# A fused attention and expert kernel: each product with v issued two steps behind its scores and ahead of the next scores

## The chip, the cores and the metric

One core of one Trainium2 chip runs the whole program. The metric is the device time of one execution in microseconds (us). Five engines work side by side: TensorE (PE in the profile, its weight loads PEld), VectorE (DVE), ScalarE (ACT), GpSimd (POOL) and SyncE (SP), which issues DMAs. Each runs its own list of instructions in order, and they meet through semaphores.

## The reference

Input x is 8 batches of 1024 tokens of 128 features. Per batch there is a modulation (shift, scale, gate) computed from a small conditioning vector.

```python
h = layernorm(x) * (1 + ca) + sa
x = x + ga * attn(h)          # layer norm, q: 8 heads of 64, one shared k and v of 64
h = layernorm(x) * (1 + cb) + sb
x = x + gb * ffn(h)           # each token goes to the one of 8 experts with the largest logit
# attn: q, k = l2norm(q) * 4, l2norm(k) * 4
#       out = softmax(q @ k.T) @ v, then @ Wout, then a layer norm
# ffn:  square(relu(h @ fc[e])) @ proj[e]
```

## The kernel before

The work on attention is cut into *turns*. A turn M (`macro` in the code) belongs to one tile of 128 tokens of one batch: `M = b * TB + m`, with eight tiles (`TB`) in a batch, so 64 turns, and a few more at the end. A turn has eight *steps* s = 0 to 7; step number `X = M * NS + s` runs from 0 to 511. One step is one piece of attention: one head, 512 query rows (half a batch, `HALF`) and 256 keys. Four steps (`jj` = 0 to 3) cover the 1024 keys of a head and half; a turn therefore finishes two heads of one half.

A step passes through the engines like this.

- *Scores* (TensorE, `scores`, L1151): four matmuls of 512 columns write keys times queries into one of two buffers in PSUM, `ps_s`. The scores are issued `LOOK` = 2 steps ahead. They wait for the exponential that last read the buffer.
- *Exponential* (ScalarE, `exp_scores`, L643): `probs`, 1024 elements per partition, f32, a ring of four (`RING`). It waits for its scores and for the product that last read the ring slot (`s_pv`).
- *Rest* (VectorE, L1012): `rest` is `probs` less its upper 16 bits, as bf16, so that the product can be done as two bf16 products.
- *Product with v* (TensorE, L1333 and L1336): sixteen matmuls of 129 columns, eight with the upper half of `probs` and eight with `rest`, accumulated over four steps in `ps_o`. It waits for `s_rest`. The first product of a head (`jj` = 0) also waits for `s_ocp`, since it overwrites `ps_o`.
- *After a head*, in steps 1 and 5: ScalarE copies `ps_o` to `o_raw` (L689), VectorE takes a reciprocal `o_rin` (L1020), GpSimd adds and scales (L496, L502).

The same steps carry the *extras*, which prepare later tiles and finish earlier ones. Those of TensorE are:

- step 0: the q and k/v projections of tile M + 8 (L1161, L1163), of `hT_a` that ScalarE copied in step 6 (L604)
- step 1: the output projection of tile M - 5 (L1257, eight short matmuls) and the transposition of `pay`, the second normalised tile, of tile M - 6 (L1266); it waits for VectorE's L1026 of step 0
- step 3: the router's logits (L1269), and in every fourth turn (m mod 4 = 2) the ranking of tokens among the experts (L1274 to L1280)
- step 5: transposition of the attention output of tile M - 4 (L1301)
- step 6: transposition of `h_a` of tile M + 9 (L1157); it waits for VectorE's L777 of step 4

VectorE's list in a turn begins each step with `rest` of that step and then has its extras: at step 0 `pay` (L1026), at step 1 `o_rin`, norms of q and k, at step 4 in turns with m mod 4 = 2 the places of the rows (L1042 to L1053), then `h_a` (L777), at step 5 the low parts of q and v, at step 7 in turns with m mod 4 = 1 the choice of the expert (L1094 to L1106).

The order is written out by hand: every engine's function `macro` lists its instructions step by step. TensorE's step before is: extras, then `scores` of step X + 2, then the product of step X - 1. After the turns of attention comes the part of the experts, in blocks of 128 rows (`expert_turn`: `turn_rows` L1201, `up` L1213 and L1215, `down` L1225), which begins inside the last turns (`tail_turns`) and runs to the end.

Of the kernel before, what the change touches and what calls it, by code (L numbers as in the profile page):

```python
# [16 lines left out]
SCALE = 16.0  # L17
LOOK = 2
RING = 4
BR = 8  # L20
UP_AHEAD = 2
T_AHEAD = 3
# [3 lines left out]
def build(nc, x, norm_g, wq, wkv, wout, out_g, router, fc, proj, c, wmod, out):  # L26
# [5 lines left out]
    TB = N // P  # L32
    NT = NB * TB
# [6 lines left out]
    NS = 8  # L40
# [8 lines left out]
    J1 = 4 * (EARLY_G + 1) - E  # L49
    NBLK = NT + E - 1 + (-(NT + E - 1)) % BR  # L50
    W = 3 * D + 4
# [6 lines left out]
    with ExitStack() as ctx:  # L58
        def sb(name, shape, dt=F32):
            return ctx.enter_context(nc.sbuf_tensor(name, shape, dt))  # L60
# [4 lines left out]
        def sem(name):  # L65
            return ctx.enter_context(nc.semaphore(name))
# [40 lines left out]

        probs = sb("probs", [P, RING, 2 * HALF])
        rest = sb("rest", [P, RING, 2 * HALF], BF16)
        o_raw = sb("o_raw", [P, 2, HT, VC])  # L110
# [53 lines left out]
        tri_n = free[:, 2 * E * J1:2 * E * J1 + E * E].rearrange("p (e f) -> p e f", e=E)  # L164
        b_in = q_T[:].rearrange("p a c h n -> p (a c h n)").bitcast(F32)[:, 0:BR * W].rearrange("p (k w) -> p k w", k=BR)
        free = probs[:].rearrange("p r n -> p (r n)")
# [40 lines left out]
        s_rest = sem("rest_ready")  # L207
# [56 lines left out]
        f_fill = sem("blocks_filled")  # L264
        f_ld = [sem(f"block_loaded_{k}") for k in range(BR)]
        f_T = sem("block_transposed")
# [10 lines left out]
        def wait(eng, s, v):  # L277

            if not isinstance(v, int) or v > 0:
                eng.wait_ge(s, v)  # L280

        def known(v, lo, hi):

            return not isinstance(v, int) or lo <= v < hi
# [30 lines left out]
        def top(ap):  # L315

            return ap.bitcast(BF16).rearrange("p (n two) -> p n two", two=2)[:, :, 1]
# [20 lines left out]
        def tail_turns(M, s):  # L338

            if not isinstance(M, int) or M < NT:  # L340
                return ()
            if M == NT:
                return {1: (-3, -2), 4: (-1,), 6: (0,)}.get(s, ())
            return {n: (3 * (M - NT) - 2 + k,) for k, n in enumerate((2, 4, 6))}.get(s, ())
# [20 lines left out]
        def _(sp):  # L365
# [35 lines left out]
            def load(j):  # L401

                k = j % BR
                wait(sp, f_yf, j + 1 - BR)
                base = sp.value_load(row_tab[0:1, j:j + 1], min_val=0, max_val=E * CAP)
# [183 lines left out]
        def _(act):  # L589
# [49 lines left out]
            def exp_scores(X, k):  # L639

                wait(act, s_scores, X + LOOK + 1)
                wait(act, s_pv, X + LOOK - RING + 1)
                a.activation(probs[:, k % RING, :], ps_s[:, k % 2, :, :].rearrange("p k n -> p (k n)"),  # L643
                             ACT.Exp).then_inc(s_exp, 1)
# [87 lines left out]
        def _(dve):  # L732
# [251 lines left out]
            def finish(j):  # L984

                k = j % BR
                wait(dve, f_sc[j % 4], 16 * (j // 4))
# [11 lines left out]
            def macro(b, par, m):  # L999
# [6 lines left out]
                for s in range(NS):  # L1006
                    X = M * NS + s
                    if known(X, 0, NT * NS):
                        wait(dve, s_exp, X + 1)
                        wait(dve, s_pv, X - RING + 1)  # L1010
                        pr = probs[:, s % RING, :]
                        v.tensor_tensor(rest[:, s % RING, :], pr, top(pr), ALU.subtract).then_inc(s_rest, 1)  # L1012
# [107 lines left out]
        def _(pe):  # L1120
# [13 lines left out]
            def scores(b, par, m, s):  # L1134

                X = (b * TB + m) * NS + s
                s2 = s + LOOK
                m2 = m + s2 // NS
                s2 %= NS
                bo, m2 = m2 // TB, m2 % TB  # L1140
                half, h, jj = m2 // 4, 2 * (m2 % 4) + s2 // 4, s2 % 4
                kp = (par + bo) % 2
                if m2 % 4 == 0 and s2 == 0:
                    wait(pe, s_qkT, 32 * (TB * (b + bo) + HT * (half + 1)))
                if m2 == 0 and s2 < 4:
                    wait(pe, s_qkT, 32 * (TB * (b + bo) + 2 * jj + 2))
                wait(pe, s_exp, X + LOOK - 1)
                for jc in range(2):
                    for part in range(2):
                        ch = 2 * jj + jc  # L1150
                        last = te.matmul(ps_s[:, s2 % 2, jc, :], k_T[:, kp, part, ch * P:(ch + 1) * P],  # L1151
                                         q_T[:, kp, half, h, :], start=(part == 0), stop=(part == 1))
                last.then_inc(s_scores, 1)
# [83 lines left out]
            def macro(b, par, m):  # L1237
                M = b * TB + m
                ta, t, r, r1, r2 = M + 9, M + 8, M - 4, M - 5, M - 6
                for s in range(NS):  # L1240
                    X = M * NS + s
# [69 lines left out]
                            wait(pe, s_dest, group_of(b, m) + 1)  # L1311
                        turn_h(ta)

                    if known(X + LOOK, 0, NT * NS):
                        scores(b, par, m, s)

                    if known(X - 1, 0, NT * NS):
                        s1 = (s - 1) % NS
                        m1 = (m - (s == 0)) % TB
                        jj = s1 % 4  # L1320
                        vp = par if m or s else 1 - par
                        if m1 == 0 and s1 < 4:
                            wait(pe, s_vst, TB * b + 2 * jj + 2)
                        if jj == 0:
                            wait(pe, s_ocp, 2 * M + s1 // 4)
                        wait(pe, s_rest, X)
                        for jc in range(2):
                            for it in range(HT):
                                o = ps_o[:, it // 2, (it % 2) * VC:(it % 2 + 1) * VC]
                                vv = v_hl[:, vp, 2 * jj + jc, 0:VC]  # L1330
                                cols_ = slice(jc * HALF + it * P, jc * HALF + (it + 1) * P)

                                te.matmul(o, top(probs[:, s1 % RING, :])[:, cols_], vv,  # L1333
                                          start=(jj == 0 and jc == 0 and it % 2 == 0),
                                          stop=False, skip_group_check=True)
                                last = te.matmul(o, rest[:, s1 % RING, cols_], vv, start=False,  # L1336
                                                 stop=(jj == 3 and jc == 1), skip_group_check=True)
                        last.then_inc(s_pv, 1)

                    for j in tail_turns(M, s):  # L1340
                        expert_turn(j)

            sweep(pe, macro)

            pe.wait_ge(s_dest, NT // GT)
# [29 lines left out]
```

## Time and profile before

| | |
|---|---|
| median of 3 runs | 1363.03 us (1361.5 to 1363.14) |
| the profiled execution | 1363.42 us, span 1361.6 us, mean granted TensorE clock 0.971 |
| TensorE matmul busy | 1286.7 us, 95% of the span |
| TensorE weight load busy | 974.5 us, 72% |
| VectorE busy | 1163.1 us, 85% |
| ScalarE busy | 909.0 us, 67% |
| GpSimd busy | 798.3 us, 59% |

The span runs from the first to the last instruction of the profiled execution. "Busy" is the time in which an engine had at least one instruction running. The attention loop fills about 81 to 1181 us, the first 81 us are set-up and the first tiles, and the last 180 us are the experts. A matmul's recorded duration reaches over the starts of the ones after it, so prices of groups of matmuls are read as distances between starts.

### The profile page before, as it was taken

The page shows a single profiled execution, that of the slowest core. Times are in us where ns is not written, and L with a number is a line of the kernel's source. Part 1 is how long each engine was busy: PE and PEld are TensorE (multiplying, and loading weights), DVE is VectorE, ACT ScalarE, POOL GpSimd, SP SyncE. Part 2 cuts the span into 40 slices and gives each one's busy share as a digit, 9 for nine tenths or more (in the row PEclk, how much of TensorE's full clock was granted, in tenths as well). Part 3 has the DMA queues.
Part 4 walks back from the last instruction along what each step waited for, and adds up shares of the span by engine and source line. Part 5 has one row for each costly group of instructions (what it writes and reads, how often), then busy time and mean ns, then how long its engine had stood idle before and what let it go on. Part 6 is the DMA issues. An engine that isn't in the chain of part 4 may idle for free.

```text
span 1361.6 us, 38121 instructions
## 1 busy us (share of the span) xinstructions
PE 1286.7 (95%) x13443; PEld 974.5 (72%) x13443; DVE 1163.1 (85%) x2658; ACT 909.0 (67%) x1574; POOL 798.3 (59%) x664
## 2 busy tenths in 40 slices
PE   3479999999999999999999999999999999898997
PEld 1146677777777777777777777777777777788996
DVE  4669999999999999999999999999999889664543
ACT  2456677777777777777777777777777666555664
POOL 2444466565757575757575757575756564564444
PEclk6589999999999999999999999999999999998999
DMA  2232221121222122222121222121212011145442
GB/s 59 56 74 62 43 61 44 43 50 36 50 42 56 33 56 42 55 33 56 42 56 33 56 42 56 33 56 38 55 30 52 17 33 45 48 129 155 141 128 61
DMA packets 137929, 76.87 MB, mean 56 GB/s; under 512 B 93673, under 2 KB 131326, under 8 KB 137744
## 3 DMA queue, kind: packets, MB, share of 16 engines
q1 hardware_dynamic: 131088, 57.32, 19.4%
q0 software_dynamic: 6656, 17.12, 3.6%
q8 instruction: 112, 1.84, 0.6%
q14 instruction: 73, 0.60, 0.2%
HBM read 34.70 MB, written 19.25 MB: 40 GB/s over the span
## 4 chain that ended last, share of the span: by engine, by line
PE 59%; DVE 20%; issue 10%; POOL 4%; ACT 3%; DMA 2%; SPq 1%; DVEq 0%; POOLq 0%; ACTq 0%
PE ps_s L1151 19%; PE ps_o L1333 10%; PE ps_o L1336 10%; DVE rest L1012 8%; PE ps_s L1225 4%; PE ps_m L1161 4%; PE ps_m L1257 3%; PE ps_s L1213 2%; POOL rq L491 2%; PE ps_s L1215 2%; DVE qs L806 2%; DVE ss L783 1%; DVE qn L792 1%; PE ps_m L1301 1%; ACT sq L620 1%
## 5 line engine op out<-in xcount | busy, mean ns | idle before, releaser
L643 ACT ACTIVATE probs<-ps_s 128x1024 f32<-128x1024 f32 x512 | 524.4, 1024 | 222.2 <-PE ps_s L1151 221.8
L1012 DVE TENSOR_TENSOR rest<-probs 128x1024 bf16<-128x1024 f32 x512 | 639.2, 1251 | 4.9 <-ACT probs L643 4.5
L1151 PE MATMUL ps_s<-q_T,k_T 128*128 128x512 f16 x2048 | 528.7, 381 | 5.5 <-DMA q_T<-qs 3.9
L1333 PE MATMUL ps_o<-v_hl,probs 128*128 128x129 bf16 x4096 | 521.3, 220 | 8.9 <-DVE rest L1012 5.0
L1336 PE MATMUL ps_o<-v_hl,rest 128*128 128x129 bf16 x4096 | 520.8, 220 | 0.0
L1333 PEld LDWEIGHTS ps_o<-v_hl,probs 128*128 128x128 bf16 x4096 | 399.1, 98 | 90.6 <-DVE rest L1012 26.7
L1336 PEld LDWEIGHTS ps_o<-v_hl,rest 128*128 128x128 bf16 x4096 | 401.4, 98 | 50.5 <-issue 0.6
L496 POOL TENSOR_TENSOR o_sum<-o_raw 128x256 f32<-128x256 f32 x128 | 141.2, 1103 | 262.5 <-ACT o_raw L689 261.9
L1151 PEld LDWEIGHTS ps_s<-q_T,k_T 128*128 128x128 f16 x2048 | 192.5, 100 | 131.7 <-issue 4.5
L491 POOL TENSOR_TENSOR rq<-zz,power 128x10 f32<-128x10 f32 x64 | 178.9, 2795 | 54.6 <-DVE zz L785 54.6
L476 POOL DMA_INDIRECT routed_rows<-pay,dest_i x64 | 100.5, 1571 | 54.5 <-issue 54.2
L502 POOL TENSOR_TENSOR o_all<-o_sum,o_rin 128x256 f32<-128x256 f32 x128 | 127.5, 996 | 5.7
L546 POOL TENSOR_TENSOR rs<-zz,power 128x1 f32<-128x1 f32 x64 | 78.3, 1224 | 72.9 <-DVE zz L753 71.7
L476 POOL DMA_INDIRECT out_dram<-qkv,tok_i x72 | 70.9, 985 | 77.6 <-DVE qkv L994 72.3
L487 POOL TENSOR_TENSOR rs<-ve,power 128x2 f32<-128x2 f32 (+1 forms) x78 | 84.7, 1086 | 26.7 <-DVE ve L753 26.3
L1225 PE MATMUL ps_s<-pj_T,probs 128*128 x576 | 81.8, 286 | 0.2
L1213 PE MATMUL ps_s<-hT,fc_sb 128*128 128x128 bf16 x576 | 77.3, 225 | 3.6 <-DVE hT_lo L981 2.9
L1161 PE MATMUL ps_m<-wq_sb,hT_a 128*128 128x512 f32 x128 | 76.9, 685 | 2.8 <-ACT hT_a L604 2.8
L611 ACT COPY qkv<-ps_m 128x512 f32<-128x512 f32 x64 | 37.5, 586 | 62.4 <-PE ps_m L1161 62.4
L1215 PE MATMUL ps_s<-hT_lo,fc_sb 128*128 128x128 bf16 x576 | 76.9, 220 | 0.0
L689 ACT COPY o_raw<-ps_o 128x516 f32<-128x516 f32 x128 | 74.6, 583 | 2.7 <-PE ps_o L1336 2.7
L1225 PEld LDWEIGHTS ps_s<-pj_T,probs 128*128 128x128 f32 x576 | 70.7, 193 | 3.4 <-issue 2.6
(173 smaller groups left out, 1585.3 us busy)
## 6 DMA issues: line engine op xcount, KB each, us to landing
q_T<-routed_rows SPq DMA_DIRECT2D x72, 194.0 KB, 2.5
x_in<-in_L_attn_x_dram SPq DMA_DIRECT2D x64, 64.0 KB, 2.4
x_res<-in_L_attn_x_dram SPq DMA_DIRECT2D x64, 64.0 KB
pay<-mod_rows SPq DMA_DIRECT2D x64, 64.0 KB, 3.2
pj_in<-n_L_ffn_expert_proj_dram SPq DMA_DIRECT2D x8, 256.0 KB, 4.0
fc_sb<-in_L_ffn_expert_fc_dram SPq DMA_DIRECT2D x8, 256.0 KB, 4.1
routed_rows<-filler SPq DMA_DIRECT2D x8, 194.0 KB, 3.4
rows_f<-mod_rows SPq DMA_DIRECT2D x8, 192.0 KB, 3.5
```

Source lines behind the costliest of these rows:

```text
L476: return g.indirect_dma_start(dst, bass.IndirectOffsetOnAxis(ap=idx, axis=0), src, None, **bounds)
L491: g.tensor_tensor(rq[:], zz[:, 0:NQK + 1], power[:, 0:NQK + 1], ALU.pow).then_inc(s_rq, 1)
L496: g.tensor_tensor(o_sum[:], o_raw[:, um, :, 0:DH], o_raw[:, um, :, DH:2 * DH], ALU.add).then_inc(s_osum, 1)
L502: g.tensor_tensor(o_all[:, uh, :, hh * DH:(hh + 1) * DH], o_sum[:], o_rin[:, um, :].rearrange("p (t o) -> p t o", o=1).broadcast_to([P, HT ...
L643: a.activation(probs[:, k % RING, :], ps_s[:, k % 2, :, :].rearrange("p k n -> p (k n)"), ACT.Exp).then_inc(s_exp, 1)
L1012: v.tensor_tensor(rest[:, s % RING, :], pr, top(pr), ALU.subtract).then_inc(s_rest, 1)
L1151: last = te.matmul(ps_s[:, s2 % 2, jc, :], k_T[:, kp, part, ch * P:(ch + 1) * P], q_T[:, kp, half, h, :], start=(part == 0), stop=(part == 1))
L1161: te.matmul(ps_m0[:, 0:INNER], hT_a[:], wq_sb[:], start=True, stop=True).then_inc(s_jq, 1)
L1213: te.matmul(ps_s[:, 0, j % 2, c4 * P:(c4 + 1) * P], wc, top(hT[:, j % 2, :]), start=(n == 0), stop=False)
L1225: last = te.matmul(ps_s[:, 1, j % 2, 0:D], act2[:, j % 2, c4 * P:(c4 + 1) * P], wd[:, c4 * D:(c4 + 1) * D], start=(c4 == 0), stop=(c4 == H ...
L1333: te.matmul(o, top(probs[:, s1 % RING, :])[:, cols_], vv, start=(jj == 0 and jc == 0 and it % 2 == 0), stop=False, skip_group_check=True)
L1336: last = te.matmul(o, rest[:, s1 % RING, cols_], vv, start=False, stop=(jj == 3 and jc == 1), skip_group_check=True)
```

## The change

In TensorE's `macro` the block of the product moves from behind `scores` to ahead of it, and it serves step X - 2 (`TRAIL` = 2), where it served step X - 1. The indices of key group, head and v buffer and the counts of the waits follow: for step X the product waits for `s_rest` to reach X - 1, which is the rest of step X - 2. A step is now: extras, product of step X - 2, scores of step X + 2. The lists of the other engines are the same, with the same waits.

```diff
+TRAIL = 2
...
-                    if known(X + LOOK, 0, NT * NS):
-                        scores(b, par, m, s)
-
-                    if known(X - 1, 0, NT * NS):
-                        s1 = (s - 1) % NS
-                        m1 = (m - (s == 0)) % TB
+                    if known(X - TRAIL, 0, NT * NS):
+                        s1 = (s - TRAIL) % NS
+                        m1 = (m - (s < TRAIL)) % TB
                         jj = s1 % 4
-                        vp = par if m or s else 1 - par
+                        vp = par if m or s >= TRAIL else 1 - par
                         if m1 == 0 and s1 < 4:
                             wait(pe, s_vst, TB * b + 2 * jj + 2)
                         if jj == 0:
                             wait(pe, s_ocp, 2 * M + s1 // 4)
-                        wait(pe, s_rest, X)
+                        wait(pe, s_rest, X - TRAIL + 1)
                         for jc in range(2):
                             for it in range(HT):
...
                         last.then_inc(s_pv, 1)
+
+                    if known(X + LOOK, 0, NT * NS):
+                        scores(b, par, m, s)
```

## Rows read from the trace of the kernel before

**Rows 1.** The page: busy time of each engine, and the chain that ended last by engine.
```profile
PE 1286.7 (95%) x13443; PEld 974.5 (72%) x13443; DVE 1163.1 (85%) x2658; ACT 909.0 (67%) x1574; POOL 798.3 (59%) x664
...
PE 59%; DVE 20%; issue 10%; POOL 4%; ACT 3%; DMA 2%; SPq 1%; DVEq 0%; POOLq 0%; ACTq 0%
```

**Rows 2.** Table of waits of TensorE, 200 to 1150 us: total us, times, longest.
```profile
PE ps_o L1333 <- DVE rest L1012: 3.1, 12, 0.3
```

**Rows 3.** Table of stretches, four turns: busy us (instructions) by engine, TensorE clock, DMA share, GB/s.
```profile
602.50:671.90 69.40, 69.06 (x727) 51.22 (x727) 66.42 (x144) 50.02 (x84) 44.96 (x33) 1.00 0.20 46
```

**Rows 4.** Timeline of a turn of kind 2, steps 0 and 1: start us, us, engine, line.
```profile
602.55 1.03 PE L1151 MATMUL ps_s<-q_T,k_T 128*128 128x512 f16 x4
...
603.41 0.22 PE L1333 MATMUL ps_o<-v_hl,probs 128*128 128x129 bf16 x1
...
603.61 1.03 ACT L643 ACTIVATE probs<-ps_s 128x1024 f32<-128x1024 f32 x1 [0.33 <-PE ps_s L1151]
...
604.32 1.11 PE L1257 MATMUL ps_m<-wout_sb,oT 128*128 128x128 f32 x8
...
604.79 0.35 DVE L1026 SCALAR_TENSOR_TENSOR pay<-t_f,rs,rows_f 128x128 f32<-128x128 f32 x1
...
605.11 0.58 ACT L689 COPY o_raw<-ps_o 128x516 f32<-128x516 f32 x1
...
605.28 0.30 PE L1266 MATMUL ps_m<-ident,pay 128*128 128x128 f32 x1
...
605.42 1.03 PE L1151 MATMUL ps_s<-q_T,k_T 128*128 128x512 f16 x4
...
606.25 0.17 DVE L1020 RECIPROCAL o_rin<-o_raw 128x4 f32<-128x4 f32 x1
606.28 0.22 PE L1333 MATMUL ps_o<-v_hl,probs 128*128 128x129 bf16 x1
```

**Rows 5.** Timeline of the same turn, steps 5 to 7.
```profile
614.13 0.22 PE L1333 MATMUL ps_o<-v_hl,probs 128*128 128x129 bf16 x1
...
614.56 0.35 DVE L777 SCALAR_TENSOR_TENSOR h_a<-t_a,rs,rows_x 128x128 f32<-128x128 f32 x1
...
615.05 0.30 PE L1157 MATMUL ps_m<-ident,h_a 128*128 128x128 f32 x1
...
616.30 0.23 PE L1333 MATMUL ps_o<-v_hl,probs 128*128 128x129 bf16 x1
...
617.23 1.22 DVE L1012 TENSOR_TENSOR rest<-probs 128x1024 bf16<-128x1024 f32 x1
...
618.51 0.23 PE L1333 MATMUL ps_o<-v_hl,probs 128*128 128x129 bf16 x1 [0.26 <-DVE rest L1012]
```

**Rows 6.** Table of waits of the weight load, 81 to 200 us.
```profile
PEld ps_o L1333 <- DVE rest L1012: 4.0, 5, 0.9
```

**Rows 7.** Timeline of a turn of kind 3, steps 0 and 1.
```profile
620.56 1.03 PE L1151 MATMUL ps_s<-q_T,k_T 128*128 128x512 f16 x4
...
622.82 0.34 DVE L1026 SCALAR_TENSOR_TENSOR pay<-t_f,rs,rows_f 128x128 f32<-128x128 f32 x1
...
624.28 0.16 DVE L1020 RECIPROCAL o_rin<-o_raw 128x4 f32<-128x4 f32 x1
```

**Rows 8.** Timeline of a turn of kind 0, steps 0 and 1.
```profile
637.72 1.03 PE L1151 MATMUL ps_s<-q_T,k_T 128*128 128x512 f16 x4
...
638.91 0.34 DVE L1026 SCALAR_TENSOR_TENSOR pay<-t_f,rs,rows_f 128x128 f32<-128x128 f32 x1
...
640.90 0.18 DVE L1020 RECIPROCAL o_rin<-o_raw 128x4 f32<-128x4 f32 x1 [0.46 <-ACT o_raw L689]
```

**Rows 9.** Timeline of a turn of kind 1, steps 0 and 1.
```profile
654.84 1.03 PE L1151 MATMUL ps_s<-q_T,k_T 128*128 128x512 f16 x4
...
656.08 0.34 DVE L1026 SCALAR_TENSOR_TENSOR pay<-t_f,rs,rows_f 128x128 f32<-128x128 f32 x1
...
658.01 0.18 DVE L1020 RECIPROCAL o_rin<-o_raw 128x4 f32<-128x4 f32 x1 [0.38 <-ACT o_raw L689]
```

## The prediction

> **What bounds the kernel now.** I read the page's engine shares first, then the chain that ended last, then the waits, and last the timeline of single steps. TensorE is busy in 95% of the span and makes 59% of the chain; VectorE follows with 85% and 20% [rows 1]. The table of waits shows how rarely TensorE stands still in the attention loop: from 200 to 1150 us it waits 12 times for VectorE's `rest`, and for nothing else [rows 2]. In a stretch of 69.40 us, which is four turns, TensorE is busy for 69.06 and VectorE for 66.42, at a granted clock of 1.00 [rows 3]. So TensorE sets the pace and VectorE has 3 us in 69, part of which is the short gap between one instruction and the next.
>
> The timeline gives TensorE's prices as distances from start to start: the scores of one step 0.86 us (602.55 to 603.41), a product with v 0.91 (603.41 to 604.32), the output projection 0.96 (604.32 to 605.28; 0.95 in most turns, which I use), a transposition 0.14 (605.28 to 605.42). ScalarE reads scores 0.20 after their last slot: its exponential starts at 603.61, 1.06 after 602.55 [rows 4]. The loop repeats every four turns, so I call a turn by its number modulo 4: kind 2 is the turn with the ranking, kind 1 the one before it, which ends in the choice of the experts. Product k is the one of the scores of step k; before, it is issued in step k + 1.
>
> Where TensorE waits today: in kind 2 product 5 starts at 616.30 and product 6 at 618.51 [rows 5]. By the prices the first was due at 615.05 + 0.14 + 0.86 = 616.05 and the second at 616.30 + 0.91 + 0.86 = 618.07, so they are 0.25 and 0.43 us late, 0.68 in a group of four turns. What releases the second is `rest`, which ends at 617.23 + 1.22 = 618.45: TensorE goes on about 0.05 after a release. The pair of waits comes in 12 groups, from 269 to 1035 us, and is all that the loop loses there.
>
> **What the change does, part by part.** TensorE's sequence before is: extras of step X, scores X+2, product X-1, extras of step X+1, scores X+3, product X. After it is: extras X, product X-2, scores X+2, extras X+1, product X-1, scores X+3. Strike out the extras and the two sequences are the same. So no product falls further behind the scores before it. The one thing that moves is each step's extras: they go from behind a product to ahead of the same product. No instruction is added or taken away and no DMA moves; ScalarE's, VectorE's, GpSimd's and SP's lists are untouched. The ring of four `probs` holds: the exponential X+2 needs product X-2, which now stands just ahead of its scores.
>
> *What this gives.* Product 6 now has the q/kv projection of the next step 0 ahead of it (over 1 us), so the 0.43 us wait is covered. The first turns have waits on `rest` of 4.0 us in five places [rows 6], where the weight load's idle time counts; at the product itself I estimate 2.4 to 2.8 us, all gone.
>
> *What this costs: operands of the extras.* An extra that starts 0.91 us earlier needs its operand 0.91 us earlier. At step 1 the transposition of `pay` (L1266) needs VectorE's L1026. Its slot becomes the start of scores 0 plus 0.86 plus 0.95. In kind 2 that is 602.55 + 1.81 = 604.36, but `pay` ends at 604.79 + 0.35 = 605.14, with the 0.05 it is 0.83 late [rows 4]. In kind 3 the slot is 622.37 and `pay` ends at 622.82 + 0.34 = 623.16: 0.84 late [rows 7]. In kinds 0 and 1 there is a margin of 0.23 and 0.18 [rows 8, 9]. At step 6 the transposition of `h_a` (L1157) moves into the place of the product at 614.13; `h_a` ends at 614.56 + 0.35 = 614.91, so 0.83 late in kind 2 [rows 5]. Behind each of these waits in TensorE's queue stand the product of the last step and the scores, so ScalarE and VectorE wait too.
>
> The Trainium skill, "PSUM — Partial Sum Buffer", section "Engine vs sequencer instructions", says that matmuls start and complete in program order, which is what speaks against this change: the product cannot overtake the transposition. If it could, the change would only give, and the sum would be the faster case below; in the trace before no product is seen ahead of an earlier extra.
>
> *What this costs: the copy of the sums.* ScalarE copies `o_raw` after product 7, VectorE's `o_rin` waits for the copy, and product 0 needs it too. Before, the extras of step 1 and scores 1 lay between product 7 and product 0. Now only the scores do. ScalarE starts 0.20 after the last slot, as with the scores, so the copy (0.58 long) ends 0.91 + 0.20 + 0.58 = 1.69 after the product's start and TensorE may go on at 1.75; product 0's slot is at 0.91 + 0.86 = 1.77. So product 0 just fits, with 0.02 to spare [rows 4]. Bounds: nothing, and 0.43, the nearest wait of a product here [rows 5]. But product 7 starts 1.07 later, and the copy with it. In kind 0: 637.72 + 0.86 + 1.09 + 1.69 = 641.36, so `o_rin` starts at 641.40 instead of 640.90 (it already waited 0.46 there), and VectorE falls 0.49 behind [rows 8]. Nothing lets it catch up before the next `pay`, as its rows are back to back.
>
> *The sum over a group* (P is TensorE's delay, V VectorE's, from P = V at the start of kind 0):
> Kind 0: V = P + 0.49, no stall.
> Kind 1: `pay` ends at 656.42 + 0.49, slot 656.65: stall 0.31. Product 7 follows at 657.09, the copy ends at 658.78, `o_rin` starts at 658.82 instead of 658.01: P = 0.31, V = 0.81 [rows 9].
> Kind 2: `pay` ends at 605.14 + 0.81, slot 604.36 + 0.31: stall 1.33. `o_rin` at 607.86 instead of 606.25: P = 1.62, V = 1.61 [rows 4]. `h_a` ends at 614.91 + 1.61, slot 614.13 + 1.62: stall 0.82. Then the two old waits are gone, minus 0.67: P = 1.77 [rows 5].
> Kind 3: `pay` ends at 623.16 + 1.61, slot 622.37 + 1.77: stall 0.68. `o_rin` at 626.68 instead of 624.28: P = 2.45, V = 2.40 [rows 7].
> So a group grows by 2.45 us, and 12 groups by 29.4. In effect a ring has closed: `pay`, transposition, product 7, copy, `o_rin`, and through VectorE's packed list to the next `pay`.
>
> Outside the groups I estimate: 2.8 saved in the first turns, 1.5 lost in the three turns before 240 us, 1.5 in the turns after 1050 us (by the same margins), 0.9 at the end, where the last product now stands behind 1.1 us of extras and the expert part waits for its copy: together plus 1.1. Total 29.4 + 1.1 = 30.5. The profiled execution had a span of 1361.6 us and took 1363.42; the median of the runs is 1363.03. The forecast is 1363.0 + 30.5 = 1393.5 us, 2.2% slower.
>
> *Unknown sizes.* No row shows how VectorE's list runs when it starts half a microsecond later beside GpSimd, so I allow the group one late operand more or one fewer, 0.82: plus or minus 10 us over the 12 groups.
>
> **The rivals.**
> *The ring closes* (my forecast, 0.68): 1384 to 1404.
> *The wait is paid once* (0.11): VectorE is not pulled back by the copy, for example because the gaps in its list close up. Then after the first 0.83 in kind 2 everything of VectorE's is 0.83 earlier against TensorE, and the other two late operands (0.83, 0.84) just fit. A group gains 0.83 - 0.67 = 0.16, in all about 3: 1366. For it: VectorE is busy for only 66.42 of 69.40. Against it: `o_rin` already waits in kinds 0 and 1, and the copy only gets later.
> *More slack for `rest`, operands in time* (0.07, the other sign): the place is product 5 to 6 of kind 2 and the first turns. It gives 12 x 0.67 + 2.8 = 10.9: 1352. It decides as soon as the extras' waits sum to less than 0.67 us in a group. Against it: `pay` and `h_a` end after the new slots in kinds 2 and 3 even if VectorE is not delayed at all.
> *The copy misses too* (0.11): with 0.02 to spare at product 0, a copy 0.2 late in each of 48 turns costs 9.6 more, and up to twice that if VectorE is dragged along: 1403 to 1413.
> *No change* (0.03): the gains and the waits cancel, 1361 to 1366.
>
> **How the numbers follow.** The likeliest case has its own range of 1384 to 1404, from the group's 2.45 plus or minus 0.8. For 8 in 10 I take part of the neighbours: 1376 to 1407. A difference under 0.2%, 2.7 us, can't be told from none here. Faster: the third case and a little, 0.07. Within 0.2%: the no-change case and part of the second, 0.06. Slower: 0.87.
>
> **What the profile after would show.** TensorE idle ahead of L1266 on VectorE's `pay` in kinds 2, 3 and a little in 1, over 1 us at the longest; ahead of L1157 on `h_a` in kind 2, about 0.8; no wait of a product for `rest` in the steady loop; the four turns 71.8 instead of 69.4 us; `o_rin` waiting for the copy in all kinds; VectorE's busy share down by the same ratio. The number of matmuls and their durations stay, and the clock stays at 1.00 in the loop. I am wrong if L1266 shows no wait, if the four turns still take 69.4 or less, or if product 0 shows a wait for `o_raw` of more than 0.1 us; also if the projection at step 0, which starts 0.91 earlier, waits for ScalarE's `hT_a`.

## The result, and the profile after

The changed kernel takes 1398.17 us in the median of 4 runs (1397.93 to 1400.01), the kernel before 1363.09 (1361.5 to 1363.46, 4 runs). The ratio is 1.0261, with a 95% interval of 1.0249 to 1.0274. The forecast was 1393.5, from 1376 to 1407. The profiled execution took 1397.93 with a span of 1396.1. Line numbers after are one higher than before, save that the product now stands at L1331 and L1334.

The page after, busy time by engine and the chain by engine. Against [rows 1] the counts are the same, and TensorE (1286.7 to 1283.1 us) and VectorE (1163.1 to 1165.0) have nearly the same busy time in a longer span: the added time is waiting.
```profile
PE 1283.1 (92%) x13443; PEld 980.6 (70%) x13443; DVE 1165.0 (83%) x2658; ACT 906.8 (65%) x1574; POOL 787.8 (56%) x664
...
PE 59%; DVE 18%; issue 12%; ACT 5%; POOL 2%; DMA 1%; SPq 0%; DVEq 0%; POOLq 0%; ACTq 0%
```

The table of waits of TensorE, 200 to 1190 us. It stands against [rows 2]: the product's waits for `rest`, 3.1 us, are gone, and two extras wait instead, 42.3 us.
```profile
PE ps_m L1267 <- DVE pay L1027: 32.0, 41, 1.4
PE ps_m L1158 <- DVE h_a L778: 10.3, 12, 1.2
```

The table of stretches, four turns from one output projection of kind 2 to that of the next. Against [rows 3] it is 2.6 us longer; VectorE's busy time is nearly the same, 66.59 after 66.42, and the granted clock is 1.00 as before.
```profile
615.48:687.49 72.01, 68.78 (x727) 51.63 (x726) 66.59 (x143) 49.81 (x84) 44.16 (x33) 1.00 0.18 45
```

The timeline of kind 2, steps 0 and 1, against [rows 4].
```profile
614.62 1.03 PE L1152 MATMUL ps_s<-q_T,k_T 128*128 128x512 f16 x4
...
615.48 1.05 PE L1258 MATMUL ps_m<-wout_sb,oT 128*128 128x128 f32 x8
...
617.40 0.34 DVE L1027 SCALAR_TENSOR_TENSOR pay<-t_f,rs,rows_f 128x128 f32<-128x128 f32 x1
...
617.89 0.30 PE L1267 MATMUL ps_m<-ident,pay 128*128 128x128 f32 x1 [1.36 <-DVE pay L1027]
...
618.03 0.22 PE L1331 MATMUL ps_o<-v_hl,probs 128*128 128x129 bf16 x1
...
618.94 1.03 PE L1152 MATMUL ps_s<-q_T,k_T 128*128 128x512 f16 x4
619.14 0.59 ACT L690 COPY o_raw<-ps_o 128x516 f32<-128x516 f32 x1 [1.86 <-PE ps_o L1334]
...
619.76 0.18 DVE L1021 RECIPROCAL o_rin<-o_raw 128x4 f32<-128x4 f32 x1 [0.82 <-ACT o_raw L690]
```
The ring (a loop of waits that leads back to its start) can be read line by line. `pay` ends at 617.74. The transposition goes off 0.15 later, and until then nothing behind it in TensorE's list could start. Product 7 follows at 618.03, the copy at 619.14, 0.20 after the product's last slot, and `o_rin` at 619.76, after standing still for 0.82.

The timeline of the same turn, step 6, against [rows 5]: `h_a` ends at 628.43, while the slot behind the scores was 626.72 + 0.86 = 627.58.
```profile
626.72 1.03 PE L1152 MATMUL ps_s<-q_T,k_T 128*128 128x512 f16 x4
...
628.09 0.34 DVE L778 SCALAR_TENSOR_TENSOR h_a<-t_a,rs,rows_x 128x128 f32<-128x128 f32 x1
...
628.58 0.30 PE L1158 MATMUL ps_m<-ident,h_a 128*128 128x128 f32 x1 [0.83 <-DVE h_a L778]
```

Kind 3 [rows 7], then kind 1 [rows 9], steps 0 and 1: the same wait, smaller.
```profile
636.83 0.30 PE L1267 MATMUL ps_m<-ident,pay 128*128 128x128 f32 x1 [0.67 <-DVE pay L1027]
...
638.69 0.18 DVE L1021 RECIPROCAL o_rin<-o_raw 128x4 f32<-128x4 f32 x1 [0.81 <-ACT o_raw L690]
...
671.37 0.30 PE L1267 MATMUL ps_m<-ident,pay 128*128 128x128 f32 x1 [0.38 <-DVE pay L1027]
```

Kind 0 [rows 8]: the table shows no wait of the transposition, though it starts 0.14 after its `pay` (which ends at 653.69), as in the other kinds. `o_rin` waits for the copy all the same, and product 0 starts 0.07 after `o_rin`.
```profile
652.94 1.05 PE L1258 MATMUL ps_m<-wout_sb,oT 128*128 128x128 f32 x8
...
653.83 0.30 PE L1267 MATMUL ps_m<-ident,pay 128*128 128x128 f32 x1
...
654.88 1.03 PE L1152 MATMUL ps_s<-q_T,k_T 128*128 128x512 f16 x4
...
655.70 0.18 DVE L1021 RECIPROCAL o_rin<-o_raw 128x4 f32<-128x4 f32 x1 [0.82 <-ACT o_raw L690]
...
655.77 0.22 PE L1331 MATMUL ps_o<-v_hl,probs 128*128 128x129 bf16 x1
```

### The profile page after: what moved, and what is told of

It is laid out like the page before. It is cut to its first block, busy times and chain, and to the rows that moved or that the text cites. A ratio compares the mean times of both kernels' runs of the same rounds, so it can differ in the third digit from the quotient of the medians.

```text
span 1396.1 us, 38121 instructions
## 1 busy us (share of the span) xinstructions
PE 1283.1 (92%) x13443; PEld 980.6 (70%) x13443; DVE 1165.0 (83%) x2658; ACT 906.8 (65%) x1574; POOL 787.8 (56%) x664
## 4 chain that ended last, share of the span: by engine, by line
PE 59%; DVE 18%; issue 12%; ACT 5%; POOL 2%; DMA 1%; SPq 0%; DVEq 0%; POOLq 0%; ACTq 0%
PE ps_s L1152 20%; PE ps_o L1331 11%; PE ps_o L1334 11%; DVE rest L1013 6%; PE ps_s L1226 5%; PE ps_s L1214 2%; ACT probs L644 2%; PE ps_m L1162 2%; PE ps_s L1216 2%; PE ps_m L1302 1%; DVE pay L1027 1%; DVE t_f L1087 1%; PE ps_m L1267 1%; DVE ss L784 1%; PE ps_m L1258 1%
## 5 line engine op out<-in xcount | busy, mean ns | idle before, releaser
L1331 PE MATMUL ps_o<-v_hl,probs 128*128 128x129 bf16 x4096 | 520.3, 220 | 2.5 <-ACT o_raw L690 2.4
L1334 PE MATMUL ps_o<-v_hl,rest 128*128 128x129 bf16 x4096 | 520.2, 220 | 0.0
L1331 PEld LDWEIGHTS ps_o<-v_hl,probs 128*128 128x128 bf16 x4096 | 403.0, 99 | 47.9 <-ACT o_raw L690 24.6
L1334 PEld LDWEIGHTS ps_o<-v_hl,rest 128*128 128x128 bf16 x4096 | 400.8, 98 | 19.3 <-issue 0.3
L497 POOL TENSOR_TENSOR o_sum<-o_raw 128x256 f32<-128x256 f32 x128 | 130.9, 1023 | 312.1 <-ACT o_raw L690 311.4
L1152 PEld LDWEIGHTS ps_s<-q_T,k_T 128*128 128x128 f16 x2048 | 179.8, 98 | 128.3 <-DMA q_T<-qs 4.4
L1258 PEld LDWEIGHTS ps_m<-wout_sb,oT 128*128 128x128 f32 x512 | 66.8, 192 | 8.5
```

The source lines that it names most:

```text
L497: g.tensor_tensor(o_sum[:], o_raw[:, um, :, 0:DH], o_raw[:, um, :, DH:2 * DH], ALU.add).then_inc(s_osum, 1)
L1331: te.matmul(o, top(probs[:, s1 % RING, :])[:, cols_], vv, start=(jj == 0 and jc == 0 and it % 2 == 0), stop=False, skip_group_check=True)
```

## The experiments

"Group" is the distance between two output projections four turns apart, read around 600 to 700 us; it was 69.40 before and 72.01 after. Ratios are to the kernel before, run beside each version on the same chip (medians 1362.67 to 1363.53 us), with the 95% interval. Edits are to the kernel after, except in one case. Waits are those from 340 to 1030 us, ten groups. In the diffs of TensorE's step, "product" is the whole block from `if known(X - TRAIL, ...)` to `last.then_inc(s_pv, 1)`.

**The place of the extras.** TensorE's step is product, extras, scores.
```diff
 X = M * NS + s
+product
 extras of steps 0, 1, 3, 5, 6
-product
 scores
```


> The changed kernel's step, but with the product of step X - 2 ahead of the extras too: product, extras, scores. By my theory (only the place of the extras counts, the two steps of trail are a renaming) TensorE's sequence is the one of the kernel before, so the time is its time: 1363, plus or minus 2. If the later product itself or its place ahead of the scores costs the 35 us, it stays near 1398.

It takes 1362.59 us, ratio 1.0002 (0.9992 to 1.0011), and its turns are 17.11, 18.00, 17.17 and 17.11 us, as before. With a trail of two steps and the product ahead of the scores nothing changes; the whole effect is that the extras stand ahead of the product.

**Only the transposition of `pay` behind the product.**
```diff
 extras of step 0; output projection
-transposition of pay
 extras of steps 3, 5, 6
 product
+transposition of pay
 scores
```


> The changed kernel with one extra, the transposition of pay in step 1, moved back behind the product; all other extras stay ahead of it. By the ring theory (pay, transposition, product 7, copy, o_rin, VectorE's list, pay) this opens the ring: no wait for pay, the copy comes 0.14 earlier than in the changed kernel, only the wait for h_a in kind 2 stays (about 1.2) and the old 0.67 are gone: a group within 0.3 us of the 69.4 before, about 1366 in all. If the waits only add up, it saves their 2.7 us a group: also 1366. If the copy of o_raw is what costs, no better than 1390.

1360.08 us, 0.998 (0.9971 to 0.999), group 69.47, turns 18.64, 16.95, 16.94 and 16.94. Its waits of TensorE:
```profile
PE ps_m L1158 <- DVE h_a L778: 8.5, 10, 1.2
PE ps_m L1337 <- DVE pay L1027: 3.8, 10, 0.4
```
One instruction of 0.14 us, moved, gives back 38 us. The time is 6 us under the 1366 that I expected. `h_a` is still waited for, and that wait no longer adds up: the turn of kind 2 takes 0.64 more than before, and each of the other three 0.17 to 0.22 less. The profiled execution was the slowest of the ten, 1363.37 us, so its trace does not show where the last 3 us of the median were gained.

**Only the transposition of `h_a` behind the product.**
```diff
 extras of steps 0, 1, 3, 5
-transposition of h_a
 product
+transposition of h_a
 scores
```


> The changed kernel with one extra, the transposition of h_a in step 6, moved back behind the product. By the ring theory nothing is gained, since the ring runs through pay, not through h_a: the 1.0 us that the profile shows in kind 2 comes back as a longer wait for pay in kind 3 (0.77 becomes about 1.3) and as the 0.25 wait for rest: 1398, plus or minus 3. If the waits of the profile simply add up, 12 times 1.0 is saved: 1386.

1397.84 us, 1.0262 (1.0245 to 1.0279), group 72.02. The wait for `h_a` is gone, and the time is that of the change:
```profile
PE ps_m L1267 <- DVE pay L1027: 28.2, 28, 1.3
```
In the kernel after, the same stretch has 22.2 us of this wait and 8.6 for `h_a`. So the 1.00 us at `h_a` costs nothing by itself. Taken away, 6.0 of the 8.6 us come back at `pay`, and in each group product 5 waits 0.25 for `rest` again. The wait for `h_a` is no arc of the ring, and the waits of the table are not a sum of independent prices.

**`o_rin` of step 1 one `rest` later.** VectorE then waits for the copy behind `rest` of step 2, not ahead of it.
```diff
-if s in (1, 5):
-    U = 2 * M - 1 if s == 1 else 2 * M
+if s in (2, 5):
+    U = 2 * M - 1 if s == 2 else 2 * M
...
```


> The changed kernel, TensorE untouched; VectorE does the reciprocal o_rin of step 1 behind the rest of step 2, so that its list no longer stops for the copy of o_raw. By the ring theory VectorE is then not pulled back, the wait for pay is paid once in a group (0.83 in kind 2) and the rest fits: a group near or a little under 69.4, 1362 to 1370 in all. If the late operands alone make the loss, without the pull through the copy, it stays at 1395 or more. GpSimd's scaling waits for o_rin and comes no later, as it stands behind a 2.8 us power.

1376.65 us, 1.011 (1.0093 to 1.0127), group 70.48. TensorE's and VectorE's waits:
```profile
PE ps_m L1267 <- DVE pay L1027: 14.8, 19, 0.9
PE ps_m L1158 <- DVE h_a L778: 3.3, 9, 0.6
...
DVE st L746 <- ACT y_o L699: 7.2, 38, 0.2
DVE ss L784 <- ACT sq L621: 3.1, 10, 0.3
```
TensorE's list is that of the change, and still 21 of its 35 us are gone: the arc from the copy back to VectorE carries most of it. It is not the only arc. VectorE now waits for two other results of ScalarE: `y_o`, which stands behind the copy in ScalarE's list, and `sq`, which stands ahead of it (643.58, the copy 644.57) and behind an exponential that waits for its scores. The time is 7 us above the upper end of what I expected.

**Trail of two with the product behind the scores.** One more 0.86 us between transposition and copy.
```diff
 extras
-product of step X - 2
 scores of step X + 2
+product of step X - 2
```


> Half of the change alone: the product is two steps behind, but stays behind the scores of its step (extras, scores, product of step X - 2). By the ring theory the way from pay to o_rin (transposition, product 7, copy) is one block of scores longer, 0.86 us in every turn: VectorE's stretches from o_rin to the next pay sum to 15.5 + 16.5 + 16.9 + 15.0 = 63.9 us in four turns, plus four times 2.79 is 75.1 instead of 69.4, 12 groups make 68 us, with a few more outside: 1430 to 1442. If only the distance of the product from its rest counts, it has the most slack of all orders and takes 1363 or less; if the loss comes from the place ahead of the scores, likewise.

1454.83 us, 1.0676 (1.0658 to 1.0694), group 75.64.
```profile
PE ps_m L1267 <- DVE pay L1027: 19.4, 27, 1.3
PE ps_m L1302 <- POOL o_all L503: 17.9, 28, 0.7
...
DVE o_rin L1021 <- ACT o_raw L690: 63.3, 37, 2.2
```
Two turns of the same kernel, the end of `pay` and `o_rin`:
```profile
621.51 0.35 DVE L1027 SCALAR_TENSOR_TENSOR pay<-t_f,rs,rows_f 128x128 f32<-128x128 f32 x1
...
624.73 0.18 DVE L1021 RECIPROCAL o_rin<-o_raw 128x4 f32<-128x4 f32 x1 [1.68 <-ACT o_raw L690]
...
640.95 0.35 DVE L1027 SCALAR_TENSOR_TENSOR pay<-t_f,rs,rows_f 128x128 f32<-128x128 f32 x1
...
644.17 0.18 DVE L1021 RECIPROCAL o_rin<-o_raw 128x4 f32<-128x4 f32 x1 [1.68 <-ACT o_raw L690]
```
Such rows cut every group into two kinds of piece: the *arc*, from the end of `pay` to the start of `o_rin`, and VectorE's *stretch* from there to the end of the next `pay`. Over four turns, from the timelines of the three kernels (the first two rows begin with kind 2, the last one with kind 1):

| | arcs | their sum | stretches | their sum | group |
|---|---|---|---|---|---|
| before | 1.11, 1.12, 1.65, 1.59 | 5.47 | 16.91, 14.97, 15.52, 16.52 | 63.92 | 69.39 |
| after | 2.02, 2.01, 2.01, 2.02 | 8.06 | 16.92, 15.00, 15.52, 16.51 | 63.95 | 72.01 |
| this kernel | 2.87, 2.87, 2.88, 2.95 | 11.57 | 16.57, 16.93, 14.99, 15.58 | 64.07 | 75.64 |

VectorE's stretches sum to nearly the same in all three; the arc differs, and here it is longer by about the scores' 0.86. In the kernel after it is the same in every turn. Here three are the same, and the fourth, of kind 0, is longer, 2.95: there the transposition starts 0.25 after its `pay`, so TensorE's own list sets it. Before, the arc is 1.11 where `o_rin` waits for nothing. The total is 13 us above my upper bound: the groups give 12 x 3.63 = 44 of the 57 us over the kernel after. The rest lies outside them. By the output projections of the same turns it is 5.0 us behind the kernel after ahead of the groups (at 260.06), 46.3 behind them (at 1113.43) and 56.9 at 1297.06, so 10.6 arise in the last turns. In the loop a wait that I had not seen, for GpSimd's `o_all`, joined without lengthening the ring.

**Only step 0's projections ahead of the product**, the one extra whose operand is early.
```diff
 projections of step 0
-other extras
 product
+other extras
 scores
```


> The changed kernel with only step 0's extras (the projections) ahead of the product; those of steps 1, 3, 5 and 6 stand behind it, as in the kernel before. By my theory this keeps the gain (product 6 covered, 0.43 in a group, 2 to 3 us in the first turns) and pays for no late operand and no later copy: 12 x 0.43 and 2.5 less than before, 1355, plus or minus 2. If the projection's own operand hT_a is late, or the cover for product 6 is taken back by a later wait of VectorE, 1361 to 1364.

1359.73 us, 0.9974 (0.9962 to 0.9985), group 69.29. The 0.43 us wait of product 6 is covered, as I had reasoned, but the group falls by 0.11 only: in the next turn product 7 is 0.25 late, and the transposition of `pay` 0.24. The gain of the change is there, and small. The time lies between the 1355 that I expected and the 1361 of the other branch.

**`pay` computed ahead of `rest` of step 0.** The operand made earlier, TensorE's list as in the change.
```diff
 if s == 0 and known(r2, 0, NT):
+    pay (waits for s_t2, s_r3)
 rest of the step
-if s == 0 ...: pay
```


> The changed kernel, TensorE untouched; VectorE makes pay ahead of the rest of step 0 instead of behind it, 1.2 us earlier in its list. By the ring theory the way from o_rin to pay gets 1.2 shorter in each turn and the wait for pay nearly vanishes in all kinds (0.1 left in kind 2), the wait for h_a stays at 0.8 to 1.3 in kind 2: a group 0.2 over 69.4, 1362 to 1368 in all. If GpSimd's power, which pay needs, is late at the earlier place, VectorE waits for it and the time lies between 1370 and 1385. If the ring is not what costs, 1395 or more.

1371.5 us, 1.0063 (1.0047 to 1.008), group 70.22. TensorE hardly waits for `pay` now; VectorE does, for GpSimd's power:
```profile
PE ps_m L1159 <- DVE h_a L778: 8.6, 9, 1.3
PE ps_m L1268 <- DVE pay L1013: 3.7, 19, 0.2
...
DVE pay L1013 <- POOL rs L547: 10.8, 30, 0.5
```
27 of 35 us come back. The time lies in the second branch of the expectation, and its wait is there: the operand of the operand was late too. That this wait makes the whole remainder is not shown, as `h_a` is still waited for, and `o_rin` for the copy (4.1 us).

**Both transpositions behind the product.**
```diff
 extras of steps 0, 3, 5; output projection
 product
+transposition of pay; transposition of h_a
 scores
```


> The changed kernel with the transpositions of pay (step 1) and of h_a (step 6) both behind the product, all other extras ahead. By my theory no operand is late; the output projection still delays product 7 and its copy by 0.95, which puts VectorE 0.36 behind, and product 5 in kind 2 waits about 0.6 for rest in place of the 1.2 for h_a: about 3 us under the variant with pay alone behind (1360), 1357, plus or minus 2. If waits simply add up, 10 us under it: 1350.

1360.92 us, 0.9982 (0.9972 to 0.9992), group 69.48: no better than with `pay`'s alone (1360.08). It is 2 us above the range that I expected (1357, plus or minus 2). `pay` is waited for 7.8 us in 20 places, at most 0.4, and product 5 waits 0.25 for `rest`, as before the change (slot 611.97 + 0.86 = 612.83, start 613.08).

**Combinations with the later `o_rin`.** The edits are those shown: projections alone ahead plus later `o_rin`; both transpositions behind plus later `o_rin`; and the kernel before plus later `o_rin`.

> Only step 0's extras ahead of the product (1359.7, a group of 69.28), and VectorE's o_rin of step 1 behind the rest of step 2. By my theory the 0.43 that the projection covers came back as waits of product 7 and of pay because VectorE's own list, which waits 0.73 us in a group for the copy of o_raw, sets the group; without that wait a group falls to about 68.6 and 12 groups give 8 us: 1352, plus or minus 3. If TensorE's list is the bound, nothing changes: 1359 to 1361.

1357.23 us, 0.9953 (0.9939 to 0.9967), group 69.16.

> The transpositions of pay and h_a behind the product (1360.9, a group of 69.47), and o_rin of step 1 behind the rest of step 2. The same theory: VectorE's wait for the copy is 9.3 us in 10 groups here, and without it a group falls to about 68.6: 1351, plus or minus 3. If TensorE's list is the bound, 1360 to 1362.

1357.48 us, 0.9954 (0.994 to 0.9968), group 69.26.

> The kernel before, with nothing but o_rin of step 1 moved behind the rest of step 2. By my theory the 0.68 that products 5 and 6 wait in kind 2 is VectorE's lateness, of which 0.84 in a group is its wait for the copy in kinds 0 and 1: the two waits go, 12 x 0.67 is 8 us: 1355, plus or minus 2. If the wait for rest comes from the ranking's load in kind 2 alone, 1362 to 1364.

1360.8 us, 0.998 (0.9971 to 0.9989), group 69.25. All three are faster than the kernel before, and 5.2 to 6.5 us slower than I expected. In the last one VectorE's wait for the copy (8.4 us in the kernel before) is gone, 0.84 in a group, and the group fell by 0.15. Part of the time went into VectorE's own instructions. First the kernel before, then this one, the same place in a group:
```profile
588.65 0.73 POOL L496 TENSOR_TENSOR o_sum<-o_raw 128x256 f32<-128x256 f32 x1 [2.86 <-ACT o_raw L689]
...
589.48 0.23 DVE L785 SCALAR_TENSOR_TENSOR zz<-clamp,zz,ss 128x9 f32<-128x9 f32 x1
```
```profile
587.50 0.73 POOL L496 TENSOR_TENSOR o_sum<-o_raw 128x256 f32<-128x256 f32 x1 [3.02 <-ACT o_raw L689]
...
587.76 0.49 DVE L785 SCALAR_TENSOR_TENSOR zz<-clamp,zz,ss 128x9 f32<-128x9 f32 x1
```
In the first, `zz` starts after `o_sum` has ended at 589.38; in the second it starts inside it and ends at 588.25, 0.02 after it. This comes in kinds 0 and 1. The four `zz` of a group take 0.92 us in the kernel before and 1.44 here, so 0.52 of the 0.84 went into them. With the projections ahead they take 1.44 too, with both transpositions behind 1.81.

**VectorE's token addition on GpSimd**, on top of projections ahead and later `o_rin`.
```diff
+wait(pool, s_sc[k1], ...)
+g.tensor_scalar_add(pay[:, k1, TOK:TOK + 1], ...).then_inc(s_tok, 1)
...
-wait(dve, s_sc[k1], ...)
-v.tensor_scalar_add(pay[:, k1, TOK:TOK + 1], ...).then_inc(s_tok, 1)
...
+wait(dve, s_sc[k1], ...)
```
The last line keeps VectorE's old wait, ahead of its next write to `pay`.

> Only the projections ahead of the product, o_rin behind the rest of step 2 (1357.2, a group of 69.15 in which VectorE waits for nothing), and VectorE's small addition to the token number (L1031 of the changed kernel, 0.14 us and 0.06 to the next) done by GpSimd at the end of its turn. By my theory VectorE's list is what sets the group now: it loses 0.2 us a turn, 0.8 a group, and TensorE's own list of about 68.5 becomes the bound: 0.65 x 12 is 8 us, 1349, plus or minus 3. If the group is set by anything but VectorE's list, 1356 to 1359. If GpSimd is pushed late by its new work, 1360 or more.

1355.51 us, 0.9942 (0.9928 to 0.9956), group 69.09. It is the lowest time of the study, 0.6% under the kernel before; its interval overlaps with that of the version it builds on (0.9939 to 0.9967). I expected 1349: the group fell by 0.07, not by 0.65. The size of the step was wrong. I had counted 0.2 us a turn for the instruction, but it lay partly inside its neighbours: from the start of `pay` to that of the next `rest` it is 0.32 us with it (599.36 to 599.68) and 0.27 without (599.43 to 599.70). From 340 to 1030 us VectorE is busy for 668.1 us with the instruction and 666.7 without. So VectorE's list became hardly shorter, and the run can't tell whether it or TensorE's list sets the group. That stays open.

## Why the prediction was right, point by point

**"Strike out the extras and the two sequences are the same."** Shown: the rotated kernel has the time and the turns of before.

**The operands of the extras.** Shown, in the places and the order of size that were forecast. Per turn, as distance between output projections:

| turn, from its output projection | before | after | measured | forecast |
|---|---|---|---|---|
| kind 2 (`pay`, `h_a`, old waits) | 18.00 | 19.63 | +1.63 | +1.33 + 0.82 - 0.67 |
| kind 3 (`pay`) | 17.17 | 17.83 | +0.66 | +0.68 |
| kind 0 | 17.11 | 17.01 | -0.10 | 0 |
| kind 1 (`pay`) | 17.11 | 17.54 | +0.43 | +0.31 |
| group | 69.39 | 72.01 | +2.62 | +2.45 |

The step that was mis-sized is "TensorE goes on about 0.05 after a release". That holds for a product: before, `rest` ends at 618.45 and product 6 starts at 618.51 [rows 5]. A transposition starts 0.15 after its operand: `pay` ends at 617.74 and it goes off at 617.89, `h_a` ends at 628.43 and it goes off at 628.58. The trace before could have told it: in kind 2 `pay` ends at 605.14 and the transposition starts at 605.28 [rows 4], in kind 3 at 623.16 [rows 7] and 623.30, 0.14 later in both. So in kinds 2 and 3 this operand came with no margin even before the change, and I had read from these rows only the price of the transposition. So the arc is 2.01 in kinds 1, 2 and 3, where my times give 1.91 (605.95 to 607.86 in kind 2): 0.30 more in a group. In kind 0 two bounds meet. The transposition starts 0.14 after its `pay` (653.69 to 653.83), and also 0.89 after the output projection began, which is what that takes where nothing is waited for (641.06 to 641.95 in the kernel with `pay` first). There I had 639.25 to 641.40, 2.15, and it is 2.01, 0.14 less, as matmuls take less in their new neighbourhood: from start to start the output projection 0.89, the q projection 0.86 and the logits 0.14, before 0.95, 0.91 and 0.20. 0.30 - 0.14 = 0.16, close to the 0.17 by which the group is off. In the turns with a stall the cheaper matmuls gave nothing; TensorE came to its slot earlier and waited longer (1.46, 1.00, 0.77 and 0.47 by my prices, where I had 1.33, 0.82, 0.68 and 0.31).

**"The copy: product 0 just fits, with 0.02 to spare."** The slot in kind 0 is 654.88 + 0.86 = 655.74, and the product starts at 655.77: 0.03 late. Nearly a miss, and the rival in which it misses did not come.

**"In effect a ring has closed."** This is what the rest hangs on, and four experiments bear on it: the arc cut at TensorE (1360.08), weakened at `o_rin` (1376.65) and at `pay` (1371.5), and lengthened by 0.86 us a turn (1454.83, where the arcs grew by 0.88 on the mean and the stretches stayed). The rival in which the wait is paid once would have had VectorE's gaps close up; `o_rin` waits 0.81 or 0.82 in each turn shown, and VectorE's stretches sum to 63.95 us after 63.92, so they don't. One thing the list of terms hides: 0.82 for `h_a` stands in it like a price of its own, and with that wait taken away the time stayed at 1397.84. Done again without it, the working says the same: TensorE is then earlier in kind 3, while VectorE isn't, and the stall there grows. In the run the turn of kind 2 fell from 19.63 to 18.96, and that of kind 3 grew from 17.83 to 18.51. The sum is right because it carries both delays along, not because each term has its price.

**"More slack for `rest`" (the other sign).** The gain is real but small: with only the projections ahead it is 3.6 us (1359.73 against 1363.36 of the kernel before beside it), where the rival had 10.9. Of the 0.67 us of a group 0.11 came off: product 5 still waits 0.25 for `rest`, and the next late things, product 7 and `pay`, stood close behind.

**Outside the groups** I had +1.1 us. The output projections of the first turn, of two points of the loop and of the last turn, before and then after:
```profile
170.32 0.33 PE L1257 MATMUL ps_m<-wout_sb,oT 128*128 128x128 f32 x1
...
256.98 0.33 PE L1257 MATMUL ps_m<-wout_sb,oT 128*128 128x128 f32 x1
...
1038.64 0.33 PE L1257 MATMUL ps_m<-wout_sb,oT 128*128 128x128 f32 x1
...
1214.76 0.28 PE L1257 MATMUL ps_m<-wout_sb,oT 128*128 128x128 f32 x1
```
```profile
165.69 0.39 PE L1258 MATMUL ps_m<-wout_sb,oT 128*128 128x128 f32 x2
...
255.05 0.27 PE L1258 MATMUL ps_m<-wout_sb,oT 128*128 128x128 f32 x1
...
1067.14 0.27 PE L1258 MATMUL ps_m<-wout_sb,oT 128*128 128x128 f32 x1
...
1248.69 0.28 PE L1258 MATMUL ps_m<-wout_sb,oT 128*128 128x128 f32 x1
```
The first turns give back 4.6 us; the rotated kernel is at 169.73 in the same place, so about 4.0 is the change's, where I had 2.4 to 2.8. Part of it is lost again before 255 us, where after is 1.9 us ahead; my terms for these stretches were 2.8 less 1.5. From there to 1038.64 in the one and 1067.14 in the other the loop grows by 28.5 + 1.9 = 30.4 us, where I had 29.4. What comes after grows by 34.5 - 28.5 = 6.0 us, 5.4 of it up to the last turn's output projection, where I had 1.5 + 0.9. This is the largest mis-sized term: 3.6 us of the 4.0 by which the difference of the spans, 34.5, exceeds the forecast 30.5. Of the 5.4 us, 3.2 arise in nine turns up to the output projection at 1211.74, where I had 1.5. The next turn takes 9.92 us before (1180.03 to 1189.95) and 12.24 after (1211.74 to 1223.98), where I had 0.9 for the last product and its copy. There the last product stands behind the late `pay`, and the expert part waits for its copy:
```profile
1213.67 0.30 PE L1267 MATMUL ps_m<-ident,pay 128*128 128x128 f32 x1 [0.81 <-DVE pay L1027]
...
1215.55 0.44 PE L1202 MATMUL ps_o<-ident,q_T 128*128 128x128 f32 x2 [0.68 <-ACT o_raw L690]
```
But the same turn takes 10.86 us in the rotated kernel, whose order is that of before, so part of its 2.3 us may not be the change's. No experiment took this apart.

## What to carry to other kernels

An instruction put ahead of another on an in-order engine delays it by the lateness of its own operand, so before moving a block ask what each instruction now ahead of it waits for, not only what the block itself waits for. If the delayed block's result goes back, through any engine, to the one that makes that operand, the lateness repeats in every turn: add up the ring, each arc once, and compare it with the turn: here a 0.14 us transposition was worth 38 us. A wait outside the ring, as the one for `h_a` here, can be removed without any gain, since the time comes back at the wait that closes the ring. Shorter work on the engine that stalls only lengthens its wait. Move the consumer, the operand or the return arc instead; here the consumer gave back 38 us, the operand 27 and the return arc 21.

## What the runs showed of the hardware

- **VectorE beside GpSimd.** The same instruction `zz` took 0.23 us after GpSimd's `o_sum` and 0.49 beside it, ending 0.02 after it. The Trainium skill, "SBUF — State Buffer", section "SBUF: two separate sides", says that VectorE, with two inputs from SBUF, and GpSimd take turns on one port pair for whole instructions; the end of `zz` right behind `o_sum` agrees. So a list of VectorE that is moved against GpSimd's changes its own length. In three versions `zz` took back 0.52, 0.52 and 0.89 us in a group of the 0.84, 0.73 and 0.93 of VectorE's wait that went away. That this is the cause of their small gain is argued from these rows; no run took it apart.
- **A matmul's price depends on its neighbours.** The q projection takes 0.91 us from start to start before (636.59 to 637.50) and 0.86 after (650.09 to 650.95), the logits 0.20 and 0.14, the output projection 0.95 and 0.89. A turn of kind 0 takes 17.11 us before, 17.01 after, and 16.97 in the kernel with `pay` first, where its transposition does not wait.
- **A restart has two prices.** After the result that releases it, a product starts 0.06 later (`rest` ends at 618.45 before, weight load at 618.50, matmul at 618.51), a transposition 0.14 or 0.15 later (`pay` ends at 617.74 after, weight load at 617.86, matmul at 617.89). Why the two differ was not tried.
- **The clock shown for the start of the program.** The profile of before has a granted clock of 0.60 in the first 60 us, that of after 1.00. Of 59 executions of the kernel before on three chips, 10 have a mean clock of 0.969 to 0.971 and 49 of 0.992 to 0.995, with medians of 1363.0 and 1363.15 us. So no cost of this difference shows here.
